# A graph convolution's two half-precision parts as one matmul of 256 columns, joined by VectorE

## The chip, the cores and the metric

The kernel runs on one core of a Trainium2 chip. The metric is the device time of one execution in microseconds (us); lower is better. The engines are TensorE (PE; its weight loads are PEld), VectorE (DVE), ScalarE (ACT), GpSimd (POOL) and SyncE (SP). They run side by side and meet at semaphores. TensorE's clock is given as the share granted of 2.4 GHz; its two levels are 1.2 and 2.4 GHz.

## The reference

A layer of a graph network on 3125 nodes with 256 features and 50000 edges, with a normalisation ahead of it and two other branches that the change does not touch:

```python
xn = _layernorm(x)
# _gcn_conv: the edges, a self loop per node, symmetric degree norm
h = x @ W
msgs = h[src] * norm[:, None]
out = jax.ops.segment_sum(msgs, dst, num_segments=num_nodes) + b
# _L0_gnn_ref: two of them
h = jax.nn.relu(_gcn_conv(xn, W1, b1, src, dst, norm, n))      # 128 wide
out = _gcn_conv(h, W2, b2, src, dst, norm, n)
x = x + out + mixer(xn)
x = x + ffn(_layernorm(x))
```

The first convolution, with 128 hidden columns, is what the change is about.

## The kernel before

The kernel is seven phases, one after another, each with its own semaphores, which are cleared at a barrier behind it (L171 to L176): `prepare`, `attention_stats`, `build_and_convolve`, `general` (only if the edges do not fit the windows), `convolve_again`, `slices`, `tokens_and_output`.

`attention_stats` leaves `s.h1`: for each of 25 blocks of 125 nodes the product of the normalised features with W1, scaled, as two fp16 parts side by side, high in columns 0 to 127 and low in columns 128 to 255. Their sum has the precision that one fp16 number lacks. The adjacency matrix is not in memory; it is made in `build_and_convolve` from the edge lists, block by block, and kept in `s.adj` as small integers in fp16.

`build_and_convolve` runs in turns (L713 to L727). Turn t builds the adjacency columns of block t (t < 25), convolves with those of block t - 2, scales block t - 3 and splits block t - 4. So there are 29 turns, of which 25 build and 25 convolve; turns 4 to 23 are a loop with four turns in its body, the others are written out. In a turn:

- VectorE makes one-hot matrices, 25 windows in four groups (two compares per group, L744). Each group waits for TensorE to have used its place in the turn before (`used`) and signals `hot`. Ahead of the fourth group stands the scaling's first step, L751: it waits for `lo_r` (GpSimd is done with that half of `z`) and for `conv` (the convolution of the turn before is complete), and computes z = PSUM * dinv + b1 from bank 7 into SBUF; it signals `biased`.
- TensorE goes through seven chunks of windows (4, 4, 4, 4, 3, 3, 3). In each it makes the builds (L823: one matmul of 125 columns per window, a one-hot product that counts the edges) and from the third chunk on five blocks of the convolution (L834). Before the first of these it waits for `biased`, since they write bank 7 anew. A block is two matmuls with the same adjacency weights, one over the high part and one over the low part, both summed into the same 128 columns. The self loops are two more, with the identity as weights (L841); the last signals `conv`.
- ScalarE copies the built chunks from PSUM into `s.adj` (L791, signals `copied`), and in between does relu and scale in place on `z` (L795, after `biased`) and the cast to the high part of `s.h2` (L799, signals `hi_r`).
- GpSimd subtracts that from `z` for the low part (L767, signals `lo_r`).

`z` has two halves that take turns. No DMA is issued in this phase.

Of the kernel before, what the change touches and what calls it, by code (L numbers as in the profile page):

```python
# [15 lines left out]
ALU = mybir.AluOpType  # L16
# [3 lines left out]
N = 3125  # L20
E = 50000
D = 256
HID = 128
BL = 125
# [37 lines left out]
def semaphore(nc, s, name):  # L62

    s.phase_semaphores.append(nc.alloc_semaphore(name=name))
    return s.phase_semaphores[-1]
# [9 lines left out]
def start_at(eng, sems, n=U):  # L75
    for x in sems:
        eng.sem_inc(x, n)  # L77
# [35 lines left out]
def blk(ap, i):  # L113

    return ap[:, bass.ds(i, 1), :].rearrange("p a c -> p (a c)")
# [11 lines left out]
def build(nc, t, out):  # L127
    with ExitStack() as ctx:
# [42 lines left out]
        for phase in (prepare, attention_stats, build_and_convolve, general,  # L171
                      convolve_again, slices, tokens_and_output):
            s.phase_semaphores = []
            phase(nc, s)
            nc.clear_and_free_semaphores(s.phase_semaphores)
            nc.all_engine_barrier(sem_only=True)  # L176
# [13 lines left out]
def view(v, shape, dt=F32):  # L190
    n = 1
    for a in shape:
        n *= a
    if dt != F32:
        v = v.bitcast(dt)[:, 0:n]
    if len(shape) == 2:
        v = v.rearrange("p (a b) -> p a b", b=shape[1])
    if len(shape) == 3:
        v = v.rearrange("p (a b c) -> p a b c", b=shape[1], c=shape[2])
    return v  # L200


def bank(s, b, p=128, a=0, n=BANK):
    return s.PS[0:p, b * BANK + a:b * BANK + a + n]
# [491 lines left out]
def build_and_convolve(nc, s):  # L696

    with ExitStack() as ctx:
        def sem(name):
            return semaphore(nc, s, "bc_" + name)  # L700
# [1 line left out]
        hots = s.aggT_all[:, :].bitcast(F16).rearrange("p (k g c w) -> p k g c w", k=2, g=WP // 2, w=2)  # L702
        iota = s.iotaW[:, :, :].unsqueeze(1)
        z = view(s.tail[0:BL, 0:2 * HID], [2, HID])
        hot, used, copied, conv = sem("hot"), sem("used"), sem("copied"), sem("conv")
        biased, scaled, hi_r, lo_r = sem("biased"), sem("scaled"), sem("hi"), sem("lo")
        NCH = len(CH)
        START = [sum(CH[:c]) for c in range(NCH)]
        CONV = 7
# [3 lines left out]
        def turns(eng, turn):  # L713


            turn(0, 0, build=True)
            turn(1, 1, build=True)
            turn(2, 0, build=True, convolve=True)
            turn(3, 1, build=True, convolve=True, scale=True)
            with eng.Fori(1, NB // 4) as r:  # L720
                for k in range(4):
                    turn(4 * r + k, k % 2, build=True, convolve=True, scale=True, split=True)
            turn(NB - 1, 0, build=True, convolve=True, scale=True, split=True)
            turn(NB, 1, convolve=True, scale=True, split=True)
            turn(NB + 1, 0, convolve=True, scale=True, split=True)
            turn(NB + 2, 1, scale=True, split=True)
            turn(NB + 3, 0, split=True)  # L727

        @block.vector
        def _(dve):  # L730
            covered = dve.value_load(s.flag[0:1, 0:1])
            with dve.If(covered == E):
                start_at(dve, [used], WB)
                start_at(dve, [biased], 1)

                def turn(t, odd, build=False, convolve=False, scale=False, split=False):
                    for g in range(GROUPS):
                        if build:
                            p0, np = PAIR0[g], PAIRS_OF[g]

                            dve.wait_ge(used, t * WB + min(2 * (p0 + np), WB))
                            for k, m in ((0, s.loT), (1, s.keyT)):
                                places = blk(m[:, :, 2 * p0:2 * (p0 + np)], t).rearrange("p (g w) -> p g w", w=2)
                                ins = dve.tensor_tensor(hots[:, k, p0:p0 + np], iota.to_broadcast([128, np, BL, 2]),  # L744
                                                        places.unsqueeze(2).to_broadcast([128, np, BL, 2]), ALU.is_equal)
                            ins.then_inc(hot, 1)
                        if scale and g == 2:

                            dve.wait_ge(lo_r, t - 2)
                            dve.wait_ge(conv, t - 2)  # L750
                            dve.scalar_tensor_tensor(z[:, 1 - odd], bank(s, CONV, BL, 0, HID), s.dinvN[:, bass.ds(t - 3, 1)],  # L751
                                                     s.sb1[:, :], ALU.mult, ALU.add).then_inc(biased, 1)

                turns(dve, turn)
            dve.end_ifs()
# [49 lines left out]
        @block.tensor  # L805
        def _(pe):
            covered = pe.value_load(s.flag[0:1, 0:1])
            with pe.If(covered == E):
                dst = bank(s, CONV, BL, 0, HID)
                fold.multiply_kx(pe)  # L810

                def turn(t, odd, build=False, convolve=False, scale=False, split=False):
                    h = 0
                    for c in range(NCH):
                        if build:
                            if c == NCH - 1:
                                pe.wait_ge(fold.kx_r, 2)
                            pe.wait_ge(copied, t * NCH + c + 1)
                            for n in range(CH[c]):
                                w = START[c] + n  # L820
                                if w % 2 == 0 and w // 2 in PAIR0:
                                    pe.wait_ge(hot, t * GROUPS + PAIR0.index(w // 2) + 1)
                                pe.matmul(bank(s, c, BL, n * BL, BL), hots[:, 0, w // 2, :, w % 2],  # L823
                                          hots[:, 1, w // 2, :, w % 2], start=True, stop=True).then_inc(used, 1)
                        if build and not convolve and c == NCH - 1:
                            fold.multiply_m(pe, t)
                        if convolve and c == 2:
                            pe.wait_ge(fold.m_r, 1)
                            pe.wait_ge(copied, t * NCH)
                            pe.wait_ge(biased, t - 1)  # L830
                        if convolve:
                            while h * (NCH - 2) < (c - 1) * NB:
                                for p in range(2):
                                    pe.matmul(dst, s.adj[0:BL, bass.ds((t - 2) * N + h * BL, BL)],  # L834
                                              s.h1[:, h, p * HID:(p + 1) * HID], start=(h == 0 and p == 0), stop=False,
                                              skip_group_check=True)
                                h += 1
                    if convolve:

                        for p in range(2):  # L840
                            mm = pe.matmul(dst, s.ident16[0:BL, 0:BL], blk(s.h1[:, :, p * HID:(p + 1) * HID], t - 2),  # L841
                                           start=False, stop=(p == 1), skip_group_check=True)
                        mm.then_inc(conv, 1)

                turns(pe, turn)
            pe.end_ifs()

# [846 lines left out]
```

## Time and profile before

| | us |
|---|---|
| median of 3 timed runs | 625.06 |
| lowest and highest | 624.2 to 625.65 |
| the profiled execution's own time | 622.96 |
| its span, first to last instruction | 620.9 |

The profile is of one execution, here one that was 0.3% quicker than the median of the timed runs. Its page gives busy time by engine and the costliest groups; the trace can also be asked for busy time by stretch, for who waited for whom, and for the instructions in order of time. A row of the timeline gives start, length, engine, line, what is written and read, and how many alike were merged; in brackets stands idle time of the engine ahead of it and what ended that. A group of matmuls lasts until the modelled end of the last one, which is about 0.22 us after its start for 128 columns, so that starts, not ends, tell the pitch. Short queue gaps on TensorE hide behind that.

The phase that is changed runs from about 142 to 282 us of the span.

### The profile page before, as it was taken

The page shows a single profiled execution, that of the slowest core. Times are in us where ns is not written, and L with a number is a line of the kernel's source. Part 1 is how long each engine was busy: PE and PEld are TensorE (multiplying, and loading weights), DVE is VectorE, ACT ScalarE, POOL GpSimd, SP SyncE. Part 2 cuts the span into 40 slices and gives each one's busy share as a digit, 9 for nine tenths or more (in the row PEclk, how much of TensorE's full clock was granted, in tenths as well). Part 3 has the DMA queues.
Part 4 walks back from the last instruction along what each step waited for, and adds up shares of the span by engine and source line. Part 5 has one row for each costly group of instructions (what it writes and reads, how often), then busy time and mean ns, then how long its engine had stood idle before and what let it go on. Part 6 is the DMA issues. An engine that isn't in the chain of part 4 may idle for free. (4 is left out here: it accounts for less than half of the span.)

```text
span 620.9 us, 13629 instructions
## 1 busy us (share of the span) xinstructions
PE 498.9 (80%) x4071; PEld 359.8 (58%) x4071; DVE 377.0 (61%) x764; ACT 232.0 (37%) x479; POOL 236.2 (38%) x306
## 2 busy tenths in 40 slices
PE   3234999988999999994999985697777777678885
PEld 1032666657999999984444473454444444344785
DVE  4372777767888888830000023899999999815332
ACT  1010433335877777852000002355555555511000
POOL 3604677770111111111000002577676767555000
PEclk9995999996999999996999985999999999965998
DMA  5202222200000000002000003222222110200122
GB/s 118 48 6 74 80 82 82 73 26 1 1 4 0 0 0 0 0 1 40 1 0 0 0 2 112 64 75 65 60 59 65 51 55 18 81 10 0 45 85 77
DMA packets 25458, 24.20 MB, mean 39 GB/s; under 512 B 3221, under 2 KB 24691, under 8 KB 25428
## 3 DMA queue, kind: packets, MB, share of 16 engines
q1 hardware_dynamic: 21218, 19.66, 11.2%
q10 hardware_dynamic: 3250, 3.20, 1.7%
q0 software_dynamic: 960, 0.96, 0.7%
q8 instruction: 16, 0.26, 0.2%
q14 instruction: 14, 0.11, 0.1%
HBM read 14.21 MB, written 6.40 MB: 33 GB/s over the span
## 5 line engine op out<-in xcount | busy, mean ns | idle before, releaser
L791 ACT ACTIVATE adj<-PS 125x500 f32 (+3 forms) x175 | 90.7, 565 | 26.7 <-PE PS L823 24.9
L834 PE MATMUL PS<-h_parts,adj 125*125 125x128 f16 x1250 | 94.4, 223 | 1.3 <-DVE tail L751 1.2
L834 PEld LDWEIGHTS PS<-h_parts,adj 125*125 (+1 forms) x1250 | 83.6, 137 | 2.7 <-issue 1.6
L962 PE MATMUL PS<-adj,h_parts 125*128 (+1 forms) x350 | 69.4, 359 | 0.0
L767 POOL TENSOR_TENSOR h_parts<-tail,h_parts 125x128 f32 (+1 forms) x25 | 21.4, 854 | 121.4 <-ACT h_parts L799 121.4
L823 PE MATMUL PS<-agg_rows 128*125 128x125 f16 x625 | 60.2, 230 | 1.5 <-issue 1.4
L744 DVE TENSOR_TENSOR agg_rows<-iotaW,loT 128x750 f16<-128x750 f16 x100 | 57.7, 577 | 4.1 <-DVEq L77 2.8
L744 DVE TENSOR_TENSOR agg_rows<-iotaW,keyT 128x750 f16<-128x750 f16 x100 | 57.7, 577 | 0.0
L914 DVE SCALAR_TENSOR_TENSOR agg_rows<-PS,inv_scale,agg_rows 128x500 f32 (+1 forms) x7 | 4.8, 683 | 79.1 <-PE PS L966 79.1
L962 PEld LDWEIGHTS PS<-adj,h_parts 125*128 125x128 f16 x350 | 32.8, 100 | 34.1 <-issue 0.2
L823 PEld LDWEIGHTS PS<-agg_rows 128*125 128x125 f16 x625 | 48.3, 142 | 4.8 <-issue 2.3
L589 POOL TENSOR_TENSOR adj<-adj,minus_half 125x8 f32<-125x8 f32 x25 | 42.7, 1708 | 16.1 <-DVE adj L552 16.1
L634 PE MATMUL PS<-adj 128*125 128x512 f32 x100 | 48.7, 610 | 0.0
L1425 PE MATMUL PS<-adj 128*125 128x512 f16 x150 | 38.6, 394 | 2.0 <-ACT adj L1273 2.0
L1439 PE MATMUL PS<-adj 125*128 125x512 f16 x150 | 39.0, 398 | 0.0
L1649 PE MATMUL PS<-adj 128*125 128x256 f16 x300 | 33.8, 273 | 4.7 <-DVE adj L1567 3.1
L1391 POOL TENSOR_TENSOR adj<-adj 125x512 f32<-125x512 f32 x25 | 37.4, 1496 | 0.0
L1416 PE MATMUL PS<-ident,adj 125*128 125x125 f16 x100 | 10.1, 224 | 33.7 <-POOL adj L1381 33.7
L1649 PEld LDWEIGHTS PS<-adj 128*125 (+1 forms) x300 | 32.6, 136 | 6.3 <-issue 4.0
L1408 PE MATMUL PS<-M,adj 128*125 128x256 f32 x100 | 29.8, 424 | 4.4 <-DMA adj<-xnT_spill 3.6
L610 ACT ACTIVATE adj<-PS 125x512 f32<-125x512 f32 x25 | 14.9, 598 | 45.6 <-PE PS L638 30.5
L1289 ACT ACTIVATE adj<-tail,adj 128x1024 f16<-128x1024 f32 x1 | 1.1, 1147 | 80.6 <-DVE adj L1354 80.6
(222 smaller groups left out, 902.4 us busy)
## 6 DMA issues: line engine op xcount, KB each, us to landing
adj<-in_x SPq DMA_DIRECT2D x50, 125.0 KB
xnT_spill<-adj SPq DMA_DIRECT2D x25, 125.0 KB, 2.0
adj<-xnT_spill SPq DMA_DIRECT2D x25, 125.0 KB, 3.2
adj<-adj SPq DMA_DIRECT2D x25, 125.0 KB
out<-adj ACTq DMA_DIRECT2D x25, 125.0 KB
adj<-in_wkvT SPq DMA_DIRECT2D x1, 512.0 KB
h_parts<-in_WxT SPq DMA_DIRECT2D x1, 512.0 KB
adj<-in_W_fx SPq DMA_DIRECT2D x1, 512.0 KB, 3.7
```

The lines of the kernel that those rows point to most:

```text
L589: pool.tensor_tensor(rs[:, u, :], ss[:, u, :], s.half[0:BL, 0:1].to_broadcast([BL, 2 * HEADS]), ALU.pow).then_inc(rs_r, 1)
L634: pe.matmul(bank(s, KV[u], BL), xnT[:, u, k * BL:(k + 1) * BL], s.Wkv[:, k, :], start=(k == 0), stop=(k == KC - 1))
L744: ins = dve.tensor_tensor(hots[:, k, p0:p0 + np], iota.to_broadcast([128, np, BL, 2]), places.unsqueeze(2).to_broadcast([128, np, BL, 2]), ...
L791: act.activation(dst, src, ACT.Copy).then_inc(copied, 1)
L823: pe.matmul(bank(s, c, BL, n * BL, BL), hots[:, 0, w // 2, :, w % 2], hots[:, 1, w // 2, :, w % 2], start=True, stop=True).then_inc(used, 1)
L834: pe.matmul(dst, s.adj[0:BL, bass.ds((t - 2) * N + h * BL, BL)], s.h1[:, h, p * HID:(p + 1) * HID], start=(h == 0 and p == 0), stop=False, ...
L962: pe.matmul(bank(s, b, 128, 0, n * BL), s.h2[:, h, p * HID:(p + 1) * HID], rhs, start=(h == 0 and p == 0), stop=False, skip_group_check=True)
L1391: pool.tensor_tensor(s.wsum, s.wsum, lg[:, u, :], ALU.add).then_inc(ut_r, 1)
L1408: pe.matmul(bank(s, G2, BL, 0, D), xnT[:, u, k * BL:(k + 1) * BL], s.M[:, k, :], start=(k == 0), stop=False)
L1425: mm = pe.matmul(bank(s, LG[TWO[u]], BL), yT[:, u, (p * KC + k) * BL:(p * KC + k + 1) * BL], Wc16[:, q, k * INNER:(k + 1) * INNER], start= ...
L1439: mm = pe.matmul(bank(s, UTB + k), y16[:, u, p * D + k * 128:p * D + (k + 1) * 128], sw16[:, u, q * INNER:(q + 1) * INNER], start=isinstan ...
L1649: mm = pe.matmul(bank(s, OB[TWO[u]], BL, 0, D), w[:, (p * PAIRS + c) * BL:(p * PAIRS + c + 1) * BL], T16[:, q, c * D:(c + 1) * D], start=( ...
```

## The change

Each block of the convolution, and the identity step, becomes one matmul over all 256 columns of `s.h1`: the high part's sums land in columns 0 to 127 of bank 7, the low part's in columns 128 to 255. VectorE adds them: after the pass that was there, which now signals a new semaphore `half`, it waits for that pass and makes a second one, z = PSUM(second half) * dinv + z, which signals `biased`.

```diff
-        hot, used, copied, conv = sem("hot"), sem("used"), sem("copied"), sem("conv")
+        hot, used, copied, conv, half = sem("hot"), sem("used"), sem("copied"), sem("conv"), sem("half")
@@ VectorE
                             dve.wait_ge(lo_r, t - 2)
                             dve.wait_ge(conv, t - 2)
                             dve.scalar_tensor_tensor(z[:, 1 - odd], bank(s, CONV, BL, 0, HID), s.dinvN[:, bass.ds(t - 3, 1)],
-                                                     s.sb1[:, :], ALU.mult, ALU.add).then_inc(biased, 1)
+                                                     s.sb1[:, :], ALU.mult, ALU.add).then_inc(half, 1)
+
+                            dve.wait_ge(half, t - 2)
+                            dve.scalar_tensor_tensor(z[:, 1 - odd], bank(s, CONV, BL, HID, HID), s.dinvN[:, bass.ds(t - 3, 1)],
+                                                     z[:, 1 - odd], ALU.mult, ALU.add).then_inc(biased, 1)
@@ TensorE
-                dst = bank(s, CONV, BL, 0, HID)
+                dst = bank(s, CONV, BL, 0, 2 * HID)
@@
                             while h * (NCH - 2) < (c - 1) * NB:
-                                for p in range(2):
-                                    pe.matmul(dst, s.adj[0:BL, bass.ds((t - 2) * N + h * BL, BL)],
-                                              s.h1[:, h, p * HID:(p + 1) * HID], start=(h == 0 and p == 0), stop=False,
-                                              skip_group_check=True)
+                                pe.matmul(dst, s.adj[0:BL, bass.ds((t - 2) * N + h * BL, BL)], s.h1[:, h, :],
+                                          start=(h == 0), stop=False, skip_group_check=True)
                                 h += 1
                     if convolve:
 
-                        for p in range(2):
-                            mm = pe.matmul(dst, s.ident16[0:BL, 0:BL], blk(s.h1[:, :, p * HID:(p + 1) * HID], t - 2),
-                                           start=False, stop=(p == 1), skip_group_check=True)
-                        mm.then_inc(conv, 1)
+                        pe.matmul(dst, s.ident16[0:BL, 0:BL], blk(s.h1, t - 2), start=False, stop=True,
+                                  skip_group_check=True).then_inc(conv, 1)
```

## Rows read from the trace of the kernel before

**Rows 1.** Page, part 1: the span and its instructions, profiled execution

```profile
span 620.9 us, 13629 instructions
```

**Rows 2.** Busy time by stretch: PE, PEld, DVE, ACT, POOL, granted clock

```profile
159.50:267.50 108.00, 106.53 (x1617) 102.73 (x1614) 89.92 (x189) 84.53 (x189) 19.65 (x21) 1.00 0.00 1
267.50:282.00 14.50, 11.11 (x181) 10.78 (x181) 2.58 (x6) 5.97 (x15) 1.71 (x4) 1.00 0.01 1
578.00:620.00 42.00, 33.80 (x300) 32.61 (x300) 12.64 (x26) 0.00 (x0) 0.00 (x0) 0.97 0.25 77
```

**Rows 3.** Waits, 155 to 283: us in total, times, longest

```profile
DVE tail L751 <- PE PS L841: 28.9, 24, 3.4
PE PS L834 <- DVE tail L751: 1.2, 2, 0.6
```

**Rows 4.** Timeline of TensorE, one turn and a loop edge

```profile
216.11 0.94 PE L823 MATMUL PS<-agg_rows 128*125 128x125 f16 x12
217.00 0.82 PE L834 MATMUL PS<-h_parts,adj 125*125 125x128 f16 x10
217.70 0.45 PE L823 MATMUL PS<-agg_rows 128*125 128x125 f16 x4
...
220.91 0.33 PE L841 MATMUL PS<-h_parts,ident 125*125 x2
221.22 0.93 PE L823 MATMUL PS<-agg_rows 128*125 128x125 f16 x12
222.04 0.32 PE L834 MATMUL PS<-h_parts,adj 125*125 125x128 f16 x2
...
226.65 0.94 PE L823 MATMUL PS<-agg_rows 128*125 128x125 f16 x12 [0.33 <-issue]
```

**Rows 5.** Timeline of VectorE, the same turn

```profile
216.64 0.67 DVE L744 TENSOR_TENSOR agg_rows<-iotaW,loT 128x1000 f16<-128x1000 f16 x1
...
220.10 0.55 DVE L744 TENSOR_TENSOR agg_rows<-iotaW,keyT 128x750 f16<-128x750 f16 x1
221.45 0.35 DVE L751 SCALAR_TENSOR_TENSOR tail<-PS,dinv_cols,scaled_b 125x128 f32<-125x128 f32 x1 [0.80 <-PE PS L841]
221.72 0.67 DVE L744 TENSOR_TENSOR agg_rows<-iotaW,loT 128x1000 f16<-128x1000 f16 x1
```

**Rows 6.** Timeline of VectorE, first, 22nd and 23rd of 25 passes of L751

```profile
159.56 0.35 DVE L751 SCALAR_TENSOR_TENSOR tail<-PS,dinv_cols,scaled_b 125x128 f32<-125x128 f32 x1 [1.00 <-PE PS L841]
...
267.57 0.35 DVE L751 SCALAR_TENSOR_TENSOR tail<-PS,dinv_cols,scaled_b 125x128 f32<-125x128 f32 x1 [0.69 <-PE PS L841]
...
272.41 0.35 DVE L751 SCALAR_TENSOR_TENSOR tail<-PS,dinv_cols,scaled_b 125x128 f32<-125x128 f32 x1 [3.31 <-PE PS L841]
```

**Rows 7.** Timelines of GpSimd's subtract and of VectorE around the first

```profile
162.93 1.20 POOL L767 TENSOR_TENSOR h_parts<-tail,h_parts 125x128 f32 x1 [24.02 <-ACT h_parts L799]
163.29 0.55 DVE L744 TENSOR_TENSOR agg_rows<-iotaW,keyT 128x750 f16<-128x750 f16 x1
164.28 0.35 DVE L751 SCALAR_TENSOR_TENSOR tail<-PS,dinv_cols,scaled_b 125x128 f32<-125x128 f32 x1 [0.44 <-POOL h_parts L767]
...
219.94 0.99 POOL L767 TENSOR_TENSOR h_parts<-tail,h_parts 125x128 f32 x1 [4.11 <-ACT h_parts L799]
...
277.41 0.43 POOL L767 TENSOR_TENSOR h_parts<-tail,h_parts 125x128 f16<-125x128 f32 x1 [3.37 <-ACT h_parts L799]
```

**Rows 8.** Timeline of TensorE, into the first of two turns without builds

```profile
272.02 0.28 PE L841 MATMUL PS<-h_parts,ident 125*125 125x128 f16 x2
272.91 3.08 PE L834 MATMUL PS<-h_parts,adj 125*125 125x128 f16 x50 [0.60 <-DVE tail L751]
```

**Rows 9.** Timeline of TensorE in the last stage, matmuls of 256 columns

```profile
578.56 6.76 PE L1649 MATMUL PS<-adj 128*125 128x256 f16 x60 [1.58 <-DVE adj L1560]
```

**Rows 10.** Timeline of VectorE, an instruction that waits for its own engine

```profile
102.67 0.18 DVE L541 BATCH_NORM_AGGREGATE adj<-adj 125x2 f32<-125x6 f32 x1 [0.17 <-DVE adj L536]
```

**Rows 11.** Timeline of ScalarE, the cast that releases GpSimd, same turn

```profile
219.44 0.30 ACT L799 ACTIVATE h_parts<-tail 125x128 f32 x1
```

## The prediction, made before the changed kernel had run

> **What bounds the kernel now.** The profiled execution took 622.96 us around a span of 620.9 [rows 1]; the median of the timed runs is 625.06. I add each sum to the execution's own time and carry the difference over to the median. The chain that ended last follows only the last stage, so the stage that is changed has to be read from its own windows, then from its waits, then instruction by instruction in order of time. The table by stretch [rows 2] has 108 us in which TensorE is busy for 106.5 at the full granted clock (2.4 GHz), and 14.5 us in which the last turns run out; VectorE is busy for 89.9 of the 108. The waits [rows 3] say that VectorE waits 28.9 us in 24 times for the convolution's last matmul, and put TensorE down as waiting for VectorE only twice, 1.2 us in all. VectorE waited for GpSimd once, for 0.44 us [rows 7]. So at first sight TensorE's stream sets the time and VectorE has room. The order of times says more.
>
> **One turn before, as a loop of dependences.** The identity matmuls end at 220.91 + 0.33 = 221.24; VectorE's L751 starts 0.21 us later, at 221.45, and runs 0.35 to 221.80; the first convolution matmul of the next turn starts at 222.04, 0.24 later [rows 4, 5]. Between, TensorE has twelve builds to do: started 221.22, at 64 ns each (the twelve take 0.93; less one matmul's 0.22, by eleven) they leave the array at 221.99. The gap up to 222.04 is 0.05 us. The report shows no idle time there because a matmul's modelled 0.22 us outlasts it, but the order of times is plain: L751 releases TensorE, and it has no cover left. The period is 221.72 - 216.64 = 5.08 us; over 21 turns, (267.57 - 159.56)/21 = 5.143 us [rows 5, 6], since every fourth turn, at the loop's edge, has 0.33 us of issue before its builds [rows 4].
>
> **TensorE's side of the change.** Removed: 25 convolution matmuls and one identity matmul a turn, with their weight loads; the ones that stay stream 256 columns. Price of two narrow ones: fifty in a turn with no builds take 3.08 us [rows 8], so (3.08 - 0.22)/49 = 58.4 ns each, 117 ns a pair. Price of a wide one: sixty of 256 columns, each with its own weights, take 6.76 us [rows 9], so (6.76 - 0.27)/59 = 110 ns. The stream itself gains only 7 ns x 26 = 0.18 us a turn. More comes from what is not stream: right after the wait ten narrow ones take 217.70 - 217.00 = 0.70 us, 70 ns each, and the four builds behind them 0.29, 73 ns each, against 58 in the stream and 64 for the twelve [rows 4]. That is the sequencer, which has one address register step and two weight-load/matmul pairs per block to issue; with one pair per block in 110 ns it should get ahead of the array. From the first convolution matmul to the end of the last, now 221.24 - 217.00 = 4.24 us, I expect 25 x 0.110 + 13 x 0.064 + 0.32 = 3.90 (0.32 is the last one's 0.27 with 128 more columns). The bounds of this gain are 0.18 and 0.4 us; I take 0.34.
>
> By the Trainium skill (TensorE: Matmul & The Clock Gate, Back-to-back issue gap) a warm matmul has a gap of N/2.4 + 2.5 ns, so joining two saves a single 2.5 ns; by that the sum would gain 0.06 us a turn in place of 0.34, which is the slow rival's direction. The same section gives 81 ns for N = 128 in streams of load and matmul; the 58.4 of this trace contradicts it.
>
> **VectorE's side.** Added each turn: a wait on `half`, and a second L751-like pass, PSUM and SBUF to SBUF, 125x128, 0.35 us. The trace has no wait of an L751 for another. Lower bound: none below zero is possible, since the second reads what the first wrote; the nearest rows are VectorE released by its own instruction, 0.17 us (L541) [rows 10], released by GpSimd, 164.28 less the end of L767 at 162.93 + 1.20 = 164.13, so 0.15 [rows 7], and by TensorE, 0.21 [rows 4, 5]. I take 0.15, because that row is the same line with its wait folded into the same register step; 0.11 to 0.21 is the range (0.11 where no register is computed: in the last turns, outside the loop, TensorE ends at 272.02 + 0.28 = 272.30 [rows 8] and L751 starts at 272.41 [rows 6]). So `biased` comes 0.35 + 0.15 = 0.50 us later. Queued behind it on VectorE are the four groups of one-hots of L744; behind it on TensorE are the convolution's first block and all later builds. None of this is covered, since the 0.05 is a gap already.
>
> **The loop after.** 0.21 + 0.35 + 0.15 + 0.35 + 0.24 + 3.90 = 5.20 us, against 5.08: the delay eats the gain. At the loop's edge the 0.33 us of issue now falls into the shadow of VectorE's two passes, so these turns cost 5.20 too.
>
> **A second loop that was slack.** GpSimd's L767 takes 0.43 us alone [rows 7], but here it starts at 219.94 and ends at 220.93, 0.28 us after the last one-hot compare (220.10 + 0.55 = 220.65) [rows 5, 7]; in an early turn it starts at 162.93, takes 1.20 and ends 0.29 after the compares too (163.29 + 0.55 = 163.84) [rows 7]. L751 of the next turn waits for it (`lo_r`). ScalarE's cast, which releases it, starts at 219.44, 3.33 us behind the turn's first build at 216.11 [rows 4, 11]; the third block's builds come some 0.3 later, which leaves it still ahead of the compares' end. After the change the compares end 0.50 later, so the loop over GpSimd is: two passes and the wait 0.35 + 0.15 + 0.27 (pitch to the next compare), compares 220.65 - 216.64 = 4.01, tail 0.28, release 0.15, together 5.21. That is a tie with TensorE's loop. What GpSimd does under the compares was told first by its rows; the Trainium skill (SBUF — State Buffer, Who interferes with whom) has the rule, that a VectorE instruction with two SBUF inputs excludes a GpSimd one that reads SBUF, and by that rule the 0.28 would stay whatever the change does to TensorE. I take 5.20 for the period.
>
> **The sum.** 21 turns x (5.20 - 5.143) = +1.2. The first convolving turn has no L751 ahead of it and gains the array's 0.4: -0.4. The 4.84 us turn from 267.57 to 272.41 [rows 6] has no edge and no registers: +0.2 for the wait beyond its builds, -0.4: -0.2. The two turns with no builds have no cover: now each takes 0.60 of wait (272.91 less 272.30), 50 x 0.0584 = 2.92 and 0.28, together 3.80 [rows 8]; then 0.60, 0.46 for the second pass and its wait (0.35 + 0.11), 25 x 0.110 and 0.32, together 4.13, so +0.33 each: +0.7. The stage's tail (last conv, passes, ScalarE, GpSimd, barrier) is serial: +0.35 + 0.11 = +0.5. The one more semaphore and the shorter code I cost at nothing: the clearing between the stages clears one more beside the thirteen others, and its price is below what is measured here; shorter code can at most take from the 0.33 of issue at the loop's edge, which is covered now. Together +1.8: 624.8 for the profiled execution, 626.8 on the median.
>
> **Rivals.**
> A (forecast, the two loops nearly tied at 5.20): 626.8. For it: every term is a row of the same stretch.
> B, not slower by what can be measured: the wait on `half` costs 0.11, because VectorE's sequencer has its register step done while the first pass runs. Both loops shrink by 0.04, to 5.16 and 5.17; with 5.16 for the period the loops cost 0.4 and the ends 0.6 as above: +1.0, 626.1. It decides below a wait of 0.13. For it: the last turns' 0.11. Against: the release by GpSimd, in the loop, took 0.15.
> C, TensorE's gain is the bare 0.18: the stretch stays 4.06, the loop 5.36, 21 x 0.22 = +4.6, the ends +1.1: 630.6. For it: TensorE refills its queue after a longer stall than now. Against: the late blocks run at 58 ns, so the array, not issue, holds them.
> D, faster: TensorE's work is what the turn waits for, as the table by stretch suggests, and VectorE's passes are covered by builds. Each turn then loses the array's 0.34 us: 24 x 0.34 = -8.2 and the tail +0.5, about 617. It decides where there are over 0.5 us between the release of TensorE and its need; the rows leave none. It needs GpSimd's subtract to slip in ahead of the compares' end too, or the second loop holds the period at 5.21 all the same; half of that gain would give about 621.
> E, the longer gap of about 0.6 us in each turn lowers the granted clock. Against it: the last stage has TensorE busy for only 33.8 of 42.0 us, at a granted 0.97 [rows 2], and the turns that run out, busy for 11.1 of 14.5, have 1.00. Were it so, a wide matmul would take about twice its 110 ns, some 2.8 us a turn more in the turns it struck; ten such turns would give 655.
>
> **Chances.** A 0.45, B 0.25, C 0.21, D 0.07, E 0.02. The range runs from B with the array's gain at its upper bound (0.04 more in 21 turns, 0.8 less, and 0.7 for the ends' terms) to C less the rounding of its ends: 624.6 to 630.2. A measurement of this kernel tells about 0.2%, 1.25 us, from no change. A's own spread, with the wait from 0.13 to 0.21 (a period of 5.18 to 5.27), is 626.4 to 628.2, of which I count a quarter inside that bound for the rounding of its terms; C lies beyond it and B mostly inside: slower 0.56, same 0.36, faster 0.08.
>
> **What would show each step.** The convolution's 625 matmuls of 256 columns at a pitch of 110 ns; TensorE's piece after the first ten blocks no longer at 70 ns. A second L751-like group of 25 with 0.15 us between the two. TensorE waiting for VectorE in nearly every turn, about 0.5 us, visible as idle of some 0.3. The period between first passes at 5.20; VectorE's first pass released by GpSimd in part of the turns. 4.1 us for the last two turns. If the first convolution matmul still follows the identity's end by 0.8 us, D is right; if the stretch behind it is 4.06, C.

## The result and the profile after

The changed kernel takes 632.21 us (median of 4 runs, 630.82 to 633.67) against 625.36 for the kernel before on the same chip: ratio 1.0109, 95% interval 1.0075 to 1.0144. Measured again it is 631.66 against 625.27, ratio 1.0100 (1.0074 to 1.0127). The change costs about 6.4 to 6.9 us. The forecast was slower by 1.8, with a range up to 630.2; the sign was right and the size was not.

First the page's first line and the busy time by stretch, with columns as in [rows 2], of the kernel after:

```profile
span 631.2 us, 12334 instructions
...
142.00:162.00 20.00, 19.04 (x137) 16.26 (x137) 15.27 (x32) 12.14 (x26) 0.00 (x0) 0.69 0.00 1
162.00:270.00 108.00, 100.88 (x1024) 93.60 (x1022) 93.25 (x202) 81.61 (x182) 20.41 (x20) 1.00 0.00 0
```

TensorE's busy time in the steady part fell from 106.5 us in 108 [rows 2] to 100.9, and VectorE's rose from 89.9 to 93.3. TensorE too now has idle time, at an unchanged clock: neither engine's own work sets the pace any more, but the way they hand over.

TensorE and VectorE in order of time, one turn of the kernel after, to be laid beside [rows 4, 5]:

```profile
220.09 0.29 PE L842 MATMUL PS<-h_parts,ident 125*125 x1
220.28 0.93 PE L827 MATMUL PS<-agg_rows 128*125 128x125 f16 x12
221.58 0.81 PE L837 MATMUL PS<-h_parts,adj 125*125 125x256 f16 x5 [0.36 <-ACT adj L795]
222.28 0.45 PE L827 MATMUL PS<-agg_rows 128*125 128x125 f16 x4
222.57 0.71 PE L837 MATMUL PS<-h_parts,adj 125*125 125x256 f16 x5
223.12 0.34 PE L827 MATMUL PS<-agg_rows 128*125 128x125 f16 x3
223.30 0.84 PE L837 MATMUL PS<-h_parts,adj 125*125 125x256 f16 x5
223.98 0.35 PE L827 MATMUL PS<-agg_rows 128*125 128x125 f16 x3
224.17 0.74 PE L837 MATMUL PS<-h_parts,adj 125*125 125x256 f16 x5
224.74 0.35 PE L827 MATMUL PS<-agg_rows 128*125 128x125 f16 x3
224.94 0.71 PE L837 MATMUL PS<-h_parts,adj 125*125 125x256 f16 x5
225.48 0.28 PE L842 MATMUL PS<-h_parts,ident 125*125 x1
...
220.59 0.35 DVE L751 SCALAR_TENSOR_TENSOR tail<-PS,dinv_cols,scaled_b 125x128 f32<-125x128 f32 x1 [0.71 <-PE PS L842]
220.98 0.35 DVE L755 SCALAR_TENSOR_TENSOR tail<-PS,dinv_cols,tail 125x128 f32<-125x128 f32 x1
221.24 0.67 DVE L744 TENSOR_TENSOR agg_rows<-iotaW,loT 128x1000 f16<-128x1000 f16 x1
...
225.98 0.35 DVE L751 SCALAR_TENSOR_TENSOR tail<-PS,dinv_cols,scaled_b 125x128 f32<-125x128 f32 x1 [0.72 <-PE PS L842]
```

The reader is to see three things. The identity step ends at 220.38; the passes start at 220.59 and 220.98, the second ends at 221.33, and the first block starts at 221.58: 1.20 us after the identity step, where it was 0.80. The row puts the idle 0.36 down to ScalarE's copy L795, but the copies that it asks for had been done long before (the last of the turn before ends at 220.32); the wait names two semaphores, and it is the second pass that ends 0.25 us ahead of the block, as L751 did before with 0.24. Second, from the first block to the end of the last matmul it is 225.76 - 221.58 = 4.18 us, against 4.24 in the turn of [rows 4] (4.27 in the middle of all turns): the wide matmuls give back next to nothing. Third, the five groups of five blocks take, start to next start, 0.70, 0.55, 0.68, 0.57 and 0.54 us, 3.04 together, where 25 x 0.110 = 2.75 was forecast.

The turn is 225.98 - 220.59 = 5.39 us; the mean of 21, from the first pass at 161.54, is 5.365 against 5.143.

TensorE's weight loads of the same turn show the pace of issue:

```profile
221.57 0.63 PEld L837 LDWEIGHTS PS<-h_parts,adj 125*125 x5 [0.50 <-issue]
222.27 0.32 PEld L827 LDWEIGHTS PS<-agg_rows 128*125 128x125 f16 x4
222.51 0.56 PEld L837 LDWEIGHTS PS<-h_parts,adj 125*125 x5
```

Behind the wait, the first five are (0.63 - 0.13)/4 = 125 ns apart, more than the array's 110. Between them stand register steps of TensorE's sequencer (`PEldq`), which compute the next block's address. How many there are (times in ns, least, median and most), in the kernel before and in the kernel after:

```profile
L834 PEldq FUSED_REGOPS  x500: 46/46/76, 164.7 to 266.8; - x167
L837 PEldq FUSED_REGOPS  x500: 46/46/76, 167.3 to 273.6; - x167
```

That is one per block in the 20 turns of the loop, in both kernels, though the kernel before has two matmuls to each. From the last block of the first group to the first build behind it another 0.20 us pass, with two more register steps, for the values that the builds' waits compare with.

TensorE at the end of the phase in the same profile, where turns have no builds and addresses are constants, to be laid beside [rows 8]:

```profile
278.65 0.27 PE L842 MATMUL PS<-h_parts,ident 125*125 125x256 f16 x1
279.91 1.28 PE L837 MATMUL PS<-h_parts,adj 125*125 125x256 f16 x10 [0.99 <-DVE tail L755]
```

Ten blocks come (1.28 - 0.27)/9 = 112 ns apart, the array's pace: here no register step stands between them. The idle of 0.99 us, 0.60 before, is all of it the wait for VectorE.

The rest of the time lies outside the phase. TensorE at the start of the last stage, and the busy time by stretch there, in the second profile of the kernel after:

```profile
584.66 9.49 PE L1649 MATMUL PS<-adj 128*125 128x256 f16 x60 [1.57 <-DVE adj L1560]
594.84 6.76 PE L1649 MATMUL PS<-adj 128*125 128x256 f16 x60 [0.68 <-DVE adj L1567]
...
585.00:595.00 10.00, 9.32 (x62) 9.08 (x61) 2.43 (x5) 0.00 (x0) 0.00 (x0) 0.74 0.15 45
595.00:629.70 34.70, 26.87 (x240) 25.92 (x239) 9.71 (x20) 0.00 (x0) 0.00 (x0) 0.97 0.26 80
```

Sixty matmuls take 9.49 us where the kernel before took 6.76 [rows 9]; the granted clock is 0.74 in that stretch and 0.97 behind it, so part of it ran at the 1.2 GHz level. The spans differ by 631.2 - 620.9 = 10.3 us: 2.2 lie ahead of the first convolution matmul, where the granted clock of 142 to 162 us is 0.69 against 0.80; 4.9 are the turns; 0.7 lie between the last convolution and the next phase; 2.6 are those sixty matmuls (9.35 us in the first profile). The second profile has a span of 629.7, and of these parts the first is gone (157.58 against 155.41 us for that first matmul), the turns are the same, and the first sixty matmuls of the last stage cost 2.7 us more again.

### The profile page after: what moved, and what is told of

Its sections match the earlier page's. It is cut to its first block and busy times, and to the rows that moved or that the text cites. A ratio compares the mean times of both kernels' runs of the same rounds, so it can differ in the third digit from the quotient of the medians.

```text
span 631.2 us, 12334 instructions
## 1 busy us (share of the span) xinstructions
PE 502.2 (80%) x3421; PEld 358.1 (57%) x3421; DVE 385.6 (61%) x789; ACT 233.0 (37%) x479; POOL 238.0 (38%) x306
## 5 line engine op out<-in xcount | busy, mean ns | idle before, releaser
L795 ACT ACTIVATE adj<-PS 125x500 f32 (+3 forms) x175 | 91.1, 563 | 31.7 <-PE PS L827 29.9
L837 PE MATMUL PS<-h_parts,adj 125*125 125x256 f16 x625 | 93.0, 281 | 8.0 <-ACT adj L795 5.6
L837 PEld LDWEIGHTS PS<-h_parts,adj 125*125 (+1 forms) x625 | 72.8, 134 | 12.0 <-issue 10.8
L771 POOL TENSOR_TENSOR h_parts<-tail,h_parts 125x128 f32 (+1 forms) x25 | 23.2, 929 | 126.3 <-ACT h_parts L803 126.3
L827 PEld LDWEIGHTS PS<-agg_rows 128*125 128x125 f16 x625 | 50.3, 144 | 6.1 <-issue 2.5
L1649 PE MATMUL PS<-adj 128*125 128x256 f16 x300 | 36.4, 285 | 4.7 <-DVE adj L1567 3.1
L1649 PEld LDWEIGHTS PS<-adj 128*125 (+1 forms) x300 | 35.2, 144 | 6.3 <-issue 4.0
```

Source lines behind the costliest of these rows:

```text
L795: act.activation(dst, src, ACT.Copy).then_inc(copied, 1)
L1649: mm = pe.matmul(bank(s, OB[TWO[u]], BL, 0, D), w[:, (p * PAIRS + c) * BL:(p * PAIRS + c + 1) * BL], T16[:, q, c * D:(c + 1) * D], start=( ...
```

## The experiments

**The join alone** (`e1_join_only`): matmuls of 128 columns, but into two halves, with both of VectorE's passes.

```diff
-pe.matmul(dst, adj_block, s.h1[:, h, :], start=(h == 0), ...)
+for p in range(2):
+    pe.matmul(dst[p], adj_block, s.h1[:, h, p * HID:(p + 1) * HID], start=(h == 0 and p == 0), ...)
```

> VectorE's join alone: the two matmuls of 128 columns stay, but write separate halves of the bank, and VectorE makes both passes. Theory (the wait for VectorE is bare, TensorE's stream per block is as before): the first convolution matmul comes 1.20 us after the end of the identity step, as in the changed kernel, in place of 0.81, and the stretch behind it stays 4.27, so a turn takes 5.47 in place of 5.08 and one at the loop's edge 5.40 in place of 5.30. With 0.2 + 0.8 + 0.4 us at the end of the phase that is +8.0, about 633.4 us. Rival (the 256-column stream is itself what costs): about 625 to 627 us, a turn of 5.1 to 5.2.

634.22 us, ratio 1.0136 (1.0087 to 1.0185). VectorE in order of time in that kernel, from one turn's first pass to the next one's:

```profile
219.72 0.35 DVE L751 SCALAR_TENSOR_TENSOR tail<-PS,dinv_cols,scaled_b 125x128 f32<-125x128 f32 x1 [0.80 <-PE PS L845]
220.10 0.35 DVE L755 SCALAR_TENSOR_TENSOR tail<-PS,dinv_cols,tail 125x128 f32<-125x128 f32 x1
...
225.20 0.35 DVE L751 SCALAR_TENSOR_TENSOR tail<-PS,dinv_cols,scaled_b 125x128 f32<-125x128 f32 x1 [0.82 <-PE PS L845]
```

The turn is 5.48 us here and 5.47 in the median, the first block 1.20 after the identity step, the stretch 4.27, each as expected. So the second pass is on the path for its whole length in an ordinary turn: all of 0.39 us (0.35 and 0.04 between the passes). At the loop's edge, where part of it hides behind the issue, a turn grows by less than 0.1; the mean of 21 turns is 5.466, 0.32 more than before.

**TensorE's part alone** (`e2_wide_only`): the second pass is left out, so the sums of the low part are not added.

```diff
-    ... ALU.mult, ALU.add).then_inc(half, 1)
-dve.wait_ge(half, t - 2)
-dve.scalar_tensor_tensor(z[:, 1 - odd], bank(s, CONV, BL, HID, HID), ...).then_inc(biased, 1)
+    ... ALU.mult, ALU.add).then_inc(biased, 1)
```

> TensorE's part alone: matmuls of 256 columns, but VectorE makes only the first pass; the low part's sums are left out. Theory (each block is bound by TensorE's instruction issue at 124 ns, in the one form as in the other): a turn of 0.81 + 4.18 = 4.99 us, 0.09 less than before; about 623 us. Rival, what the prediction said (the array binds at 110 ns per block): a turn of 4.75 us, about 617 us.

621.88 us, ratio 0.9937 (0.9908 to 0.9966). VectorE's first passes in two turns that follow each other:

```profile
219.64 0.35 DVE L751 SCALAR_TENSOR_TENSOR tail<-PS,dinv_cols,scaled_b 125x128 f32<-125x128 f32 x1 [0.72 <-PE PS L839]
...
224.64 0.35 DVE L751 SCALAR_TENSOR_TENSOR tail<-PS,dinv_cols,scaled_b 125x128 f32<-125x128 f32 x1 [0.72 <-PE PS L839]
```

The turn is 5.00 to 5.02 and the mean of 21 is 5.03, 0.11 less than before. The turn of 4.75 that goes with the prediction's 110 ns per block is out, and 617 us with it. The two parts add up: 0.32 more by the join and 0.11 less by the wide matmuls is 0.21 in the mean turn, and the changed kernel has 5.365 - 5.143 = 0.22.

**192 columns in place of 256** (`e8_192_columns`): half of the low part's columns are left out.

```diff
-dst = bank(s, CONV, BL, 0, 2 * HID)
+dst = bank(s, CONV, BL, 0, 3 * HID // 2)
-... s.h1[:, h, :], ...
+... s.h1[:, h, 0:3 * HID // 2], ...
```

> The changed kernel with matmuls of 192 columns in place of 256: half of the low part's columns are left out. Theory (the address step ahead of each block makes 124 ns of issue, whatever streams behind it): the turns in the loop stay at 5.35 us (5.38 less the shorter last matmul); only the two turns without builds, which have no register addresses, shrink, from 4.01 to about 3.35 us. About 630 us. Rival (the stream binds): 64 columns less in 26 matmuls is 0.027 x 26 = 0.7 us a turn, turns of 4.7 us, 617 us.

628.32 us, ratio 1.0044 (1.0011 to 1.0078). TensorE in order of time in that kernel:

```profile
218.17 0.79 PE L837 MATMUL PS<-h_parts,adj 125*125 125x192 f16 x5 [0.34 <-ACT adj L795]
218.88 0.45 PE L827 MATMUL PS<-agg_rows 128*125 128x125 f16 x4
219.17 0.63 PE L837 MATMUL PS<-h_parts,adj 125*125 125x192 f16 x5
219.63 0.38 PE L827 MATMUL PS<-agg_rows 128*125 128x125 f16 x3
219.88 0.79 PE L837 MATMUL PS<-h_parts,adj 125*125 125x192 f16 x5
220.51 0.38 PE L827 MATMUL PS<-agg_rows 128*125 128x125 f16 x3
```

A quarter of the convolution's stream is gone and the group behind the wait takes 0.71 us as with 256 columns (0.70), the third 0.63 (0.68). Turns are 5.35 us, and the stretch from the first block on is 4.16 in the median of the loop's turns in place of 4.20. Where addresses are constants it is otherwise, in the same kernel: the last turn with builds, which stands outside the loop, falls from 4.81 to 4.12 us and its stretch from 3.82 to 3.13, which is the whole 26 x 0.027, and the turns without builds fall from 4.01 to 3.32. This settles that in the loop the stretch is not the array's. Some groups do shrink (0.46 against 0.55), because issue gets ahead during the builds, but the three builds behind take 0.25 us in place of 0.18.

**The changed kernel with TensorE's loop written out** (`e3_after_written_out`), and the kernel before likewise (`e4_before_written_out`): constant addresses on TensorE, the loop kept on the others.

```diff
+if written_out:
+    for t in range(4, NB - 1):
+        turn(t, t % 2, build=True, convolve=True, scale=True, split=True)
+else:
     with eng.Fori(1, NB // 4) as r:
-turns(pe, turn)
+turns(pe, turn, written_out=True)
```

> The changed kernel with TensorE's loop over turns written out, so that no address is computed in a register; all other engines keep the loop. Theory (the register step ahead of each block makes 124 ns): blocks at 109 ns, the first block 1.0 us after the identity step, and the turn then held by the loop over VectorE's compares and GpSimd's subtract at about 5.10 us, so 5.6 us less than the changed kernel: 626.6 us. Rival (a 256-column matmul with new weights takes 124 ns here by itself): turns of 5.3 to 5.4, 632 us. Second rival: the longer instruction stream costs fetches, seen as gaps of its own.

621.73 us, ratio 0.9940 (0.9907 to 0.9973).

> The kernel before with TensorE's loop written out. Theory: the first block comes 0.6 us after the identity step (0.81 with registers), blocks at 116 ns; TensorE's loop would be 4.56 us, the one over VectorE's compares and GpSimd 0.27 + 4.01 + 0.28 + 0.15 = 4.71, so turns of 4.7 us: 21 x 0.43 = 9 us less than before, 616 us. Rival (instruction issue isn't what binds, only the array and the wait): turns of 5.0, 623 us or more.

618.21 us, ratio 0.9853 (0.9794 to 0.9912). TensorE in order of time, in the first and then in the second:

```profile
214.59 0.73 PE L841 MATMUL PS<-h_parts,adj 125*125 125x256 f16 x5 [0.38 <-ACT adj L799]
215.15 0.41 PE L831 MATMUL PS<-agg_rows 128*125 128x125 f16 x4
215.40 0.71 PE L841 MATMUL PS<-h_parts,adj 125*125 125x256 f16 x5
215.94 0.34 PE L831 MATMUL PS<-agg_rows 128*125 128x125 f16 x3
```

```profile
214.13 0.76 PE L838 MATMUL PS<-h_parts,adj 125*125 125x128 f16 x10
214.73 0.41 PE L827 MATMUL PS<-agg_rows 128*125 128x125 f16 x4
214.98 0.74 PE L838 MATMUL PS<-h_parts,adj 125*125 125x128 f16 x10
```

Five wide blocks now take 0.54 to 0.56 us in every group, the stretch is 3.82 us in place of 4.18, the first block comes at 1.10 in place of 1.20, and the turn is 4.91. The kernel before gains as much without wide matmuls: 3.99 in place of 4.27, the first block at 0.71 in place of 0.81, no 0.33 us at the loop's edge, turns of 4.70. No fetch gaps are seen. With constant addresses the wide blocks save 3.99 - 3.82 = 0.17 us a turn, which is the 7 ns x 26 of the prediction. Writing out takes away the register steps of the waits as well as those of the addresses, so the two are parted only by the rows above: within a group, where nothing but address steps stands between the weight loads, the pace is 125 ns.

By the Trainium skill (TensorE: Matmul & The Clock Gate, Back-to-back issue gap) a single matmul of 256 columns has a gap of 109 ns at the full clock. The trace agrees in every group where the addresses are constants (0.54 to 0.56 us for five); in the loop it agrees only in the groups for which issue had got ahead (0.54 to 0.57), not in the other two (0.70 and 0.68).

The first expectation was wrong about what holds the turn: 5.10, by GpSimd's subtract, was expected, and 4.91 came. The trace of `e3_after_written_out` shows why; GpSimd, then VectorE:

```profile
217.35 1.30 POOL L775 TENSOR_TENSOR h_parts<-tail,h_parts 125x128 f32 x1 [3.61 <-ACT h_parts L807]
...
218.62 0.35 DVE L755 SCALAR_TENSOR_TENSOR tail<-PS,dinv_cols,scaled_b 125x128 f32<-125x128 f32 x1 [0.25 <-PE PS L846]
```

The pass starts at 218.62, the subtract ends at 218.65. So it doesn't wait for this one: `lo_r` asks for the subtract of the turn before, since `z` has two halves. The loop that the prediction worked out does not exist. What holds the turn in `e3_after_written_out` is TensorE's own loop, 1.10 + 3.82 us.

The second expectation, turns of 4.7, came true for a reason other than its own. It took 4.71 from that same loop over GpSimd and 4.56 for TensorE's; the turn of 4.70 is TensorE's, 0.71 + 3.99. The waits of `e4_before_written_out` seem to speak for GpSimd, since they put 8.3 us of VectorE's waiting, in 20 times, down to its subtract. But that subtract is again not the one that `lo_r` asks for, and the pass starts 0.21 us behind the identity step there as in every other kernel.

**The wait one chunk later**, in the changed kernel (`e5_after_later`), the kernel before (`e6_before_later`), and with TensorE's loop written out in the kernel before (`e7_before_wo_later`) and in the changed one (`e11_after_wo_later`):

```diff
-if convolve and c == 2:
+if convolve and c == 3:
     ...
-    while h * (NCH - 2) < (c - 1) * NB:
+    while h * (NCH - 3) < (c - 2) * NB:
```

> The changed kernel, but the wait for biased and the first blocks stand one chunk of builds later (chunk 3 in place of 2; 25 blocks in four chunks), so that four more builds cover VectorE's two passes. Theory (0.5 us of bare stall per turn): the first block stays at 1.20 us, the stretch behind it loses its four builds, 4.18 to about 3.87, so turns of 5.1 and 21 x 0.27 = 5.6 us less than the changed kernel: 626.5. Rival (TensorE's issue binds the whole turn and the stall is only where it shows): turns of 5.3 or more, 631.

628.75 us, ratio 1.0063 (1.0037 to 1.0088): 3 us better than the changed kernel, not 5.6. The first block stays at 1.20 us, and the stretch is 3.97, not 3.87; turns are 5.18. Four builds did move into the stall, but builds between the blocks were also where issue got ahead: behind the wait seven blocks now take 0.94 us, 134 ns each.

> The kernel before with the same shift by one chunk. Theory: the sixteen builds end 0.99 us after the identity step, later than VectorE's release at 0.81; the turn is then TensorE's own 0.99 + 3.97 = 4.96, against 5.08: 21 x 0.1 = 2.5 us less, 623. Rival (the wait was covered): no change, 625.4.

622.52 us, ratio 0.9976 (0.9940 to 1.0012), an interval that takes in no change at all; the trace's mean turn is 4.98, 0.16 less than before.

> The kernel before with TensorE's loop written out and the shift by one chunk, a candidate to beat both kernels. Theory: first block at 0.82 us, 3.74 behind it, turns of 4.56 against 4.70 with the writing out alone: 3 us less than that, 615. Rival (ScalarE's copies or VectorE's compares take over): turns of 4.7.

615.30 us, ratio 0.9852 (0.9808 to 0.9897). The turns are 4.64, not 4.56, with 0.80 us to the first block and 3.84 behind it; of the 3 us by which the median lies below that of `e4_before_written_out` they account for 1.3, and the rest is within the spread of the latter's four executions (614.3 to 619.6). This and `e4_before_written_out` beat the kernel before by some 8 to 10 us and the changed one by more; they are the version to keep, and they have narrow matmuls.

> The changed kernel with TensorE's loop written out and the wait one chunk later: both causes taken away at once. TensorE alone would have turns of 1.10 + 3.57 = 4.67 us. Theory: now VectorE binds, since its two passes, the wait and eight compares take from 0.21 to 4.88 us after the identity step in every run, 4.67 us, and the next pass can't start sooner; turns of 4.7 to 4.8 us, 616 to 618 us, so no better than the kernel before with the same two edits (615.3). Rival (the GpSimd subtract, which ends 0.28 us after the compares, holds the next pass, as the prediction had it): turns of 5.1 us.

621.06 us, ratio 0.9892 (0.9816 to 0.9968). Turns are 4.90, so the shift by one chunk gave nothing beyond the writing out. Neither side of the expectation holds. The waits of that kernel, then TensorE, VectorE and GpSimd in order of time:

```profile
DVE tail L755 <- PE PS L846: 4.2, 18, 0.2
PEld PS L831 <- DVE agg_rows L748: 3.0, 19, 0.2
```

```profile
218.81 0.22 PE L831 MATMUL PS<-agg_rows 128*125 128x125 f16 x1
219.17 0.95 PE L841 MATMUL PS<-h_parts,adj 125*125 125x256 f16 x7
219.96 0.57 PE L831 MATMUL PS<-agg_rows 128*125 128x125 f16 x3
220.37 0.82 PE L841 MATMUL PS<-h_parts,adj 125*125 125x256 f16 x6
...
219.53 0.67 DVE L748 TENSOR_TENSOR agg_rows<-iotaW,keyT 128x1000 f16<-128x1000 f16 x1
...
221.56 1.68 POOL L775 TENSOR_TENSOR h_parts<-tail,h_parts 125x128 f32 x1 [3.21 <-ACT h_parts L807]
...
223.18 0.35 DVE L755 SCALAR_TENSOR_TENSOR tail<-PS,dinv_cols,scaled_b 125x128 f32<-125x128 f32 x1 [0.23 <-PE PS L846]
```

Three builds take 220.37 - 219.96 = 0.41 us in place of 0.18: they wait for the fourth group of one-hots, whose compare ends at 220.20. It stands behind both passes on VectorE. Ahead of the first block TensorE still waits for the second pass: the last of the sixteen builds starts at 218.81 and the first block at 219.17, 1.10 us after the identity step as without the shift, where the kernel before with the same two edits has 0.80. The four builds that were moved there shorten that wait by their 0.24 us, and 0.23 come back as the wait for the one-hots. So the second pass stays on the path by two ways at once: it releases the blocks, and it pushes back the compares behind it on VectorE's queue. The subtract is stretched to 1.68 us by the compares and ends at 223.24, after the next pass has started at 223.18: again it holds nothing. On the stretching the trace agrees with the rule of the Trainium skill that the prediction cited (SBUF — State Buffer, Who interferes with whom), and it shows that the stretching costs no time.

**The changed kernel again** (`after_again`), unaltered.

> The changed kernel once more, unaltered, to part what the changed phase costs from what the first profile showed outside it. Inside the phase and its tail the profile has +5.6 us; the other 4.7 us of the span's difference lie in a later first convolution matmul (2.2) and in the last stage (2.6). Theory (those come and go with the granted clock of the execution profiled): the median lies 5 to 7 us above the kernel before, and a second profile has the same turns of 5.38 us and a different amount outside. Rival (the change itself moves the ramp and the last stage): both come again, and the median lies 8 to 10 us above.

631.66 us: 6.39 above the kernel before. Turns of 5.38 again, 125.42 us from the first identity step to the last (125.52 in the first profile, 120.46 before). The late first matmul did not come again; the slow start of the last stage did. So the theory held for the median, the turns and the first matmul, and the rival for the last stage.

## Why the prediction was wrong

*TensorE's side.* This is the step that failed. It said that "with one pair per block in 110 ns it should get ahead of the array", and took 3.90 us for the stretch, with 4.06 as the far bound. It is 4.18. Issue was named as what made the narrow blocks slow behind the wait, rightly: 125 ns a block. But it was priced as if it went with the number of matmuls. It goes with the register steps, of which the addresses take one per block in both kernels; behind a wait 125 ns pass per block with two matmuls of 128 columns, one of 256 or one of 192. Rival C had the direction, but even its 4.06, "the bare 0.18", took the array as the bound, and the array is not what is waited for. This term was 0.28 us a turn too small, 5.9 us in 21 turns. By its parts: the 25 blocks took 3.04 us where 2.75 was forecast, the thirteen builds 0.86 for 0.83, and the identity step 0.28 for 0.32.

*VectorE's side.* The second pass as bare 0.35 us, with no cover, was right (`e1_join_only`). The wait on `half` was taken as 0.15, with bounds of 0.11 to 0.21; it is 0.04 (220.98 less the first pass's end at 220.94). None of the nearest rows was a bare wait: in the trace a semaphore instruction and a register step of 0.05 us stand ahead of L751 in the loop, a semaphore instruction of 0.05 us ahead of L541, and neither ahead of L755, where the wait is the instruction's own. The 0.15 of the GpSimd row was not a release at all (see the second loop). This term was 0.11 us a turn too dear and hid 2.3 us of the other's error: period 5.20 + 0.28 - 0.11 = 5.37, measured 5.38 in an ordinary turn and 5.365 in the mean. That the forecast missed by no more than it did is in part luck, two errors that cancel.

*The second loop*, over GpSimd, was wrong in kind: the index of `lo_r` was read one turn too late. It set no number, as it tied with TensorE's loop by chance, but it would have hidden any gain. The row with 0.44 us that VectorE is said to have waited for GpSimd [rows 7] seemed to support it; but the identity step ended at 164.05, 0.23 us ahead of the pass at 164.28, which is L751's usual delay behind TensorE.

*The loop's edge.* That its 0.33 us would fall into the passes' shadow was right: 5.30 to 5.32 us in those turns against 5.38 in the others, where before they were the longer ones.

*The ends.* Forecast +0.6 us over the first convolving turn, the 22nd, the two without builds, and the tail. Measured: -0.2, 0.0, +0.2 each and +0.5 to 0.7, together +0.7 to +0.9. The forecast of 4.13 us for a turn without builds is 4.01; the difference is the wait, 0.04 for 0.11, and the identity step, 0.27 for 0.32.

*The range.* Its top, 630.2, lay below its own rival C. C's terms, 4.6 and 1.1 us above 625.06, give 630.8 and not 630.6, and C had a chance of 0.21. What the phase and its tail cost by the profiles, 5.2 to 5.6 us, would alone have put the median at 630.3 to 630.7.

*Outside the phase.* Nothing was forecast. In both profiles of the changed kernel the first sixty matmuls of the last stage run in part at the lower clock level and take 2.6 and 2.7 us more. All other variants have it too (44.6 to 45.1 us from the first of that stage's 300 matmuls to the end of the span) but `e2_wide_only` and `e6_before_later`, which like the kernel before do not (42.2 to 42.3). The phases between the changed one and that stage are the same instructions in all. The time at which the stage begins does not decide it by itself: it begins at 574.8, 575.4 and 578.6 us in the three without it, and at 574.3 and 579.1 in two that have it. What does, and in how many of the timed executions it happens, stays open. Phase and tail cost 5.2 to 5.6 us by the two profiles; the 6.4 to 6.9 of the medians would need this in part of the executions, which no run shows.

## What to carry to other kernels

In a loop over a register, price a group of TensorE instructions by its register steps as well as by its columns: 125 ns per new address here, which a matmul of 128 columns twice or 256 once does not fill. Before joining matmuls, find a place in the same profile where the same work has constant addresses, here the last turns, and compare the pitch: what the loop takes beyond it, a change of columns does not touch. And a pass added to an engine that looks 17% idle costs its whole length if the other engine's next step is released by it; look at how much stands between the release and its use.

## What was not expected of the hardware

A VectorE instruction that waits for the one ahead of it by a semaphore alone started 0.04 us after its end, where the one of [rows 10], with a semaphore instruction ahead of it, took 0.17. The pass L751, released by TensorE, starts 0.21 to 0.23 us behind it in the loop of the kernels before and after, with a register step ahead of it, and 0.11 to 0.12 outside the loop. The GpSimd subtract of 125x128 took 0.43 us alone and up to 1.68 while VectorE ran its compares back to back, in the changed kernel with two edits; where it overlapped them it ended 0.28 or 0.29 us after the last of them in nearly every turn of every run. Written out, TensorE's loop had no visible cost of fetching: 0.33 us at each loop's edge went away and nothing came for it.
